# Reordering VectorE's work inside the image rounds of a four-layer convolution kernel: rests of q and k ahead of the taps, third parts one block later, weighing of the experts at block 62

### Which function is being tuned?

```python
# L0: 3x3 convolution with sign weights, summed in groups of 16 products;
#     each group is rounded and clipped to -16..15, the sum wraps to 8 bits
psum = einsum(patches.reshape(B, HW, 36, 16), sign(W))          # 36 groups
acc  = round(clip(psum / 16, -16, 15)).sum(groups)
x1   = wrap8(acc) * 16 * mean(abs(W))
# L1: self-attention over all 3136 positions, d = 8
q, k, v = wq @ x1 + bq, wk @ x1 + bk, wv @ x1 + bv
x2 = gamma * softmax(q.T @ k) @ v + x1
# L2: depthwise 3x3, batch norm, relu, channels under a threshold cut;
#     pointwise 1x1, batch norm, relu, cut again
# L3: router picks 2 of 8 experts for each image;
#     out = silu(bn(shared 1x1)) + sum of gate * bn(w2 @ silu(bn(w1 conv 3x3))) + x3
```

### What does the change do?

Three things change in VectorE's program, and nothing in any other engine's. The rests of q and k of a block come behind its clips and in front of its taps, flags and weighing, where they stood behind all of these. The third parts of the first six q and k come three blocks behind their rests instead of two; the last k and q are as before. In rounds 1 and 2 the weighing of the two experts and the gating of their biases are at blocks 62 to 64 instead of 48 to 50.

```diff
 PLANS = (
     Plan(tuple(1 + 9 * k // 5 for k in range(2 * KK)), 33, 34, 37, (39, 41), 46, 48, 50, 52, 54),
-    Plan(tuple(1 + 6 * k // 5 for k in range(2 * KK)), 23, 24, 27, (29, 31), 40, 42, 44, 46, 48),
-    Plan(tuple(1 + 6 * k // 5 for k in range(2 * KK)), 23, 24, 27, (29, 31), 40, 42, 44, 46, 48),
+    Plan(tuple(1 + 6 * k // 5 for k in range(2 * KK)), 23, 24, 27, (29, 31), 40, 42, 44, 46, 62),
+    Plan(tuple(1 + 6 * k // 5 for k in range(2 * KK)), 23, 24, 27, (29, 31), 40, 42, 44, 46, 62),
     Plan(tuple(1 + k // 2 for k in range(2 * KK)), 24, 25, 34, (37, 39), 46, 49, 51, 55, 57),
 )
...
                         l0_result(b, X1_AT[b][m])
                     for j in MAINS[b][m] if ahead else ():
                         clip(b, j)
+                    for i in QK_AT[b][m] if ahead else ():
+                        qk_left(b, i)
                     if b < 0:
                         setup(m)
                     else:
...
                             gate_biases(b)
                         if b == B - 1 and m == 12:
                             zero_pads(1)
-                    for i in QK_AT[b][m] if ahead else ():
-                        qk_left(b, i)
-                    for i in QK_AT[b][m - 2] if ahead and m > 1 else ():
+                    for i in QK_AT[b][m - 3] if ahead and m > 2 else ():
                         if i < LAST_K:
                             last_third(b, i)
                     if ahead and LAST_K in QK_AT[b][m]:
```

### What does the profiler show before the change?

How to read it: one execution, slowest core, us unless ns; L and a number is a source line. 1 busy time by engine, 2 the same in 40 slices (tenths; PEclk the granted TensorE clock), 3 DMA queues, 4 the chain that set the end, 5 groups by cost and what they waited for, 6 DMA issues and landing times.

```text
span 1097.5 us, 20461 instructions
## 1 busy us (share of the span) xinstructions
PE 963.5 (88%) x7128; PEld 402.9 (37%) x7128; DVE 787.0 (72%) x2006; ACT 816.5 (74%) x1971; POOL 151.0 (14%) x290
## 2 busy tenths in 40 slices
PE   0679699998777899998889899988889899999998
PEld 0336333333333233344443233344444333343333
DVE  7457699996866999968554999958554899965200
ACT  0477799997776899977775899976775899943311
POOL 0000045220000352210000352200000122210000
PEclk9979989998796899999999899999999899999999
DMA  7994006903435069022430668023420600002400
GB/s 240 288 317 125 20 1 239 289 1 87 132 107 124 1 210 305 14 69 77 122 77 9 129 230 268 1 54 86 128 76 9 130 1 1 2 2 56 96 15 15
DMA packets 97828, 113.98 MB, mean 104 GB/s; under 512 B 8430, under 2 KB 93950, under 8 KB 97726
## 3 DMA queue, kind: packets, MB, share of 16 engines
q1 hardware_dynamic: 95264, 109.79, 35.6%
q10 hardware_dynamic: 2462, 2.89, 0.8%
HBM read 51.12 MB, written 48.11 MB: 90 GB/s over the span
## 4 chain that ended last, share of the span: by engine, by line
ACT 37%; PE 34%; issue 15%; DVE 10%; DMA 1%; SPq 1%; POOL 0%; DVEq 0%; ACTq 0%; POOLq 0%
ACT probs L696 26%; PE acc L1018 12%; PE work L848 6%; ACT rounded L673 5%; PE acc L917 3%; DVE probs L1287 3%; PE acc L862 2%; ACT probs L680 2%; PE acc L1012 2%; PE acc L1034 2%; PE work L876 2%; ACT factor L701 2%; PE work L906 2%; DVE rounded L1238 1%; DVE dw_y L1332 1%
## 5 line engine op out<-in xcount | busy, mean ns | idle before, releaser
L696 ACT ACTIVATE probs<-work,neg_max 128x448 f32<-128x448 f32 (+1 forms) x700 | 434.6, 648 | 13.2 <-DVE neg_max L1254 13.2
L1254 DVE TENSOR_REDUCE neg_max<-work 128x1 f32<-128x448 f32 (+1 forms) x700 | 393.5, 616 | 8.2 <-PE work L906 8.2
L917 PE MATMUL acc<-probs,rounded 128*64 128x448 f32 (+3 forms) x1600 | 336.3, 502 | 2.3 <-POOL rounded L628 2.2
L673 ACT ACTIVATE rounded<-work 128x784 int16<-128x784 f32 x288 | 226.4, 819 | 95.3 <-PE work L848 89.3
L906 PE MATMUL work<-k,q 96*64 96x448 bf16 x1372 | 248.5, 381 | 21.2 <-ACT probs L696 9.7
L628 POOL TENSOR_TENSOR rounded<-v_bias,v_factor 128x256 f32<-128x256 f32 (+1 forms) x200 | 108.1, 561 | 816.5 <-DVE v_factor L1271 816.5
L848 PE MATMUL work<-front,w_lhs 96*64 96x392 bf16 x1152 | 161.6, 370 | 61.4 <-DVE probs L1287 22.5
L1238 DVE TENSOR_SCALAR rounded<-rounded 128x784 bf16<-128x784 int16 x288 | 101.8, 360 | 127.7 <-ACT rounded L673 126.7
L906 PEld LDWEIGHTS work<-k,q 96*64 96x64 bf16 x1372 | 78.5, 109 | 284.3 <-ACT probs L696 272.7
L696 ACT ACTIVATION_READ_ACCUMULATOR probs<-work,neg_max 128x1 f32 (+1 forms) x700 | 154.3, 220 | 0.0
L1018 PE MATMUL acc<-x_hv,chosen 128*64 128x392 f32 x768 | 153.0, 497 | 0.7 <-DVE x_pad L1319 0.6
(11 more groups left out here) (193 smaller groups left out, 639.7 us busy)
## 6 DMA issues: line engine op xcount, KB each, us to landing
im2col<-parts SPq DMA_DIRECT2D x72, 609.0 KB, 7.7
front<-im2col SPq DMA_DIRECT2D x288, 152.2 KB, 2.8
x_hv<-x SPq DMA_DIRECT2D x24, 406.0 KB, 8.4
front<-x SPq DMA_DIRECT2D x8, 406.0 KB, 8.5
out<-shared SPq DMA_DIRECT2D x32, 98.0 KB, 2.2
xf<-in_x SPq DMA_DIRECT2D x6, 406.0 KB, 10.2
x_hv<-in_L_conv_w ACTq DMA_DIRECT2D x1, 2304.0 KB, 14.5
k<-in_L_conv_w ACTq DMA_DIRECT2D x1, 256.0 KB
```

Of the source, the lines that this page charges most:

```text
L673: act.activation(rounded[:, m % RING], ring_banks(b, "main", m), ACT.Copy).then_inc(round_done, 1)
L696: act.activation(probs[0:rows, odd, u], work[0:rows, energy_bank(t % TURN, u), 0:KEYS], ACT.Exp, bias=neg_max[0:rows, odd, u:u + 1], accum ...
L917: mm = pe.matmul(acc[C * h:C * h + C, s, 0:n], v_scaled[0:rows, odd, u, :], probs[0:rows, odd, u, at:at + n], start=(t == 0), stop=(t == N ...
L1254: dve.tensor_reduce(neg_max[0:rows, t % 2, u:u + 1], work[0:rows, energy_bank(t % TURN, u), 0:KEYS], AX.X, ALU.max, negate=True).then_inc( ...
```

### How long did it take before?

| what | value |
|---|---|
| time, median of 3 runs | 1099.91 us (1098.45 to 1100.39) |
| the profiled execution: its own time, and its span | 1099.43 us, 1097.5 us |
| TensorE (PE) busy, share of the span | 963.5 us, 88% |
| ScalarE (ACT) busy | 816.5 us, 74% |
| VectorE (DVE) busy | 787.0 us, 72% |
| GpSimd (POOL) busy | 151.0 us, 14% |
| granted TensorE clock, mean | 0.947 |
| chain that ended last | ACT 37%, PE 34%, issue 15%, DVE 10% |

### Did it help?

Change in run time: -0.99%.

| | before | after |
|---|---|---|
| time, median of 5 runs each | 1098.45 us (1096.98 to 1100.39) | 1088.51 us (1084.32 to 1090.29) |
| ratio of after to before | | 0.9901, 95% interval 0.9874 to 0.9928 |
| the profiled execution: time, span | 1099.43, 1097.5 us | 1084.32, 1082.4 us |
| TensorE busy | 963.5 us | 945.9 us |
| VectorE busy | 787.0 us | 786.0 us |

The kernel got 1.0% faster, three times what was forecast and outside the range. The profiled execution of after is its fastest run, 4.2 us under the median, so its trace shows more of a gain (15.1 us of span) than a typical run has. VectorE did the same work. TensorE, with the same 7128 products, was busy 17.6 us less: a part of them ran faster. The clock has two levels in the records, 2.4 GHz (granted 1.00) and 1.2 GHz (0.50), and after spent less time at the lower one.

What follows compares the result with a forecast made beforehand. The prediction took TensorE to bound the rounds that interleave first layer and convolution. Gains of 1.0 + 1.0 + 0.6 + 1.8 + 1.1 = 5.5 us at most, taken as 3.3 us, gave 1096.6 us, range 1093.8 to 1100.6.

Steps and rivals of the forecast that it cites:

- TensorE bounds the rounds, and only its waits for VectorE can shrink: Rounds interleaving first layer and experts' convolution: TensorE busy 110.5 of 125 us, VectorE 76.8; no work added or removed.
- The third part stands in front of the values, and TensorE waits for these: Waits for values shrink: 1.0 us in each of two like rounds, 0.6 in round 0, up to 1.8 in setup.
- the 0.6 us counted for round 0: Round 0: gain of 0.6 us, all that TensorE waited for values there.
- the 1.8 us counted for the setup round: Setup round: up to 2 x 0.9 = 1.8 us gained, from 2.2 us of waits for values in two places.
- Part of it comes back as waits for ScalarE's rounding: Part of the at most 5.5 us gained returns as waits for ScalarE's rounding, so 3.3 us was taken.
- The sum of 5.5 us at most: Whole kernel: 1.0 + 1.0 + 0.6 + 1.8 + 1.1 us, the most the change could gain.
- The rests gain 1.1 us in all: Rests of q and k: 0.1 us for the one behind the weighing, 1 us in all for round 0.
- The strongest way to a slower kernel: Taps and clips slide 1 us, TensorE waits for sums and y's cut: net 0.5-1 us lost in three rounds, 1102.5 us; slower 0.08.
- The weighing goes to where TensorE still convolves and costs nothing: Weighing moves to where TensorE still has convolution to do; no cost counted.

### Why was the prediction wrong?

The main cause of the gain is the third parts, which left their place right in front of the values in VectorE's program: with that part alone the kernel took 1086.1 us, ratio 0.9889 (0.9852 to 0.9927), and with the whole change 1088.5 us. A third part is VectorE's last step for a block of q or k, which nobody needed soon; the operation on the values behind it frees PSUM banks that TensorE waits for. It stood right in front of the values at 16 places, moving it three blocks behind its rest takes it away at 12, and the waits of TensorE's first-layer products for the values fell from 6.3 to 2.6 us over the kernel (to 1.4 with the third parts alone).

The move paid twice. A line fitted through 80 runs of eight variants, of their time against their time at 1.2 GHz, gives 0.194 us for each us at 1.2 GHz. By it the change is worth 6.1 us (+- 1.3) at an equal clock, and TensorE also spent on average 25 us less at 1.2 GHz (86 for 111 us of a run), worth 4.9 us. Together these are 11.0 us, the difference of the means. With the third parts moved in rounds 1 and 2 only, the kernel took 1096.2 us: 3.7 us (+- 0.8) at an equal clock, and no time at 1.2 GHz saved (113 for 111 us of a run).

Step by step:

- *TensorE bounds the rounds, and only its waits for VectorE can shrink.* The bound was right, and in round 1, at full clock before and after, the waits were most of the gain: TensorE was busy 111.0 us before and 110.6 after, the stage took 125.8 and 124.1 us. As a statement on the kernel it was wrong. TensorE's own products became faster, since its clock stayed up longer: of 17.6 us less busy time over the kernel, 5.7 us are in the setup round and 7.3 us in round 0. The term was missing from the sum, although the page of before shows the clock down in those stages (tenths of 7 in the setup round, of 7 and 6 in round 0). This is the step that failed, a term put at nothing that measured 4.9 us. The order alone, 6.1 us, would have ended at 1092.4 us from the median of before in this comparison (1098.45), or 1093.8 from the one the forecast started from (1099.91), at or under the range's lower end of 1093.8; the clock took it to 1088.5.
- *The third part stands in front of the values, and TensorE waits for these.* The mechanism was right, the size for rounds 1 and 2 too small: 1.0 us for each, measured 1.63 and 1.79. In round 1 the waits for the values fell by 1.2 us; the other 0.4 us is TensorE's busy time at the same clock (111.0 to 110.6 us), which no run explains. With the third parts moved alone the waits for the values in round 1 fell from 1.7 to 0.2 us and the round lost 1.92 us. For the other rounds the terms were too large as waits: of the 0.6 us counted for round 0 nothing went (0.6 us before and after), and of the 1.8 us counted for the setup round 1.2 us did (2.2 to 1.0). The two stages got 4.05 and 4.67 us shorter, with 20.5 and 13.7 us less at 1.2 GHz, so they don't show their share of order by themselves.
- *Part of it comes back as waits for ScalarE's rounding.* None did in rounds 1 and 2: these waits were 1.8 us in each of them before, with the third parts moved, and with the whole change. In round 0 they rose from 3.1 to 4.4 us, so some did come back there. The sum of 5.5 us at most was cut to 3.3; the order alone is worth 6.1 (+- 1.3), so the cut was too deep.
- *The rests gain 1.1 us in all.* They gained nothing. VectorE was idle for ScalarE's first part before most rests, and with the rests put first alone the kernel took 1099.2 us, ratio 1.0012 (0.9996 to 1.0027), 1.1 us (+- 0.8) more than before at an equal clock. The tap slides behind the rest as forecast, and costs: TensorE's waits for the values in round 1 rose from 1.7 to 2.1 us, and rounds 1 and 2 took 0.29 us more each. The strongest way to a slower kernel that was named, taps and clips sliding behind the rests, had the sliding right, at 0.3 us in each of rounds 1 and 2 where it put 0.5 to 1 us a round; but TensorE's longer waits in round 1 were for the values, not for the sums that it named (1.6 us before and with the rests first).
- *The weighing goes to where TensorE still convolves and costs nothing.* Right: moved alone it gave 0.9995 (0.998 to 1.0011).

That the clock is a cause and not only a companion is shown by work added to the kernel before. Six short products in each of 13 waits of the setup round and of round 0, which write a bank that nobody reads, with VectorE's order untouched, made it 7.4 us faster (1091.3 us, ratio 0.9924, 0.9896 to 0.9952). Round 0 went from 102.1 us with 47.8 us at 1.2 GHz to 97.8 us with 14.3. With the same products added to both orders, the distance between them shrank from 10 to 6.3 us (5.9 us by the ratios to the kernel before on each one's chip), about what order has at an equal clock.

The attention stages, where nothing was changed, gave another 3.0 of the 15.1 us between the two traces. Each has a stretch at 1.2 GHz near its start. VectorE's row maxima there wait for TensorE; over the kernel before, and then after, their rows on the page are:

```profile
L1254 DVE TENSOR_REDUCE neg_max<-work 128x1 f32<-128x448 f32 (+1 forms) x700 | 393.5, 616 | 8.2 <-PE work L906 8.2
```

```profile
L1254 DVE TENSOR_REDUCE neg_max<-work 128x1 f32<-128x448 f32 (+1 forms) x700 | 392.7, 616 | 5.8 <-PE work L906 5.7
```

These waits fell from 8.2 to 5.8 us. Attention 2 and 3 had 6.8 us at 1.2 GHz for 10.2, which fits; attention 1 lost 0.83 us with 10.2 in both traces, where the slow stretch ended 11.6 us into the stage before and 10.2 us after. Other traces go the same way for attention 1: 118.8 us with the stretch ending 10.0 us into the stage (third parts alone), 119.6 us with 11.6 (weighing late alone). That the place of the stretch makes that difference is argued, not shown.

What exactly lets the clock fall stays open. In the trace of before it fell at 70 us, after waits of 1.45 and 0.42 us; in the trace of after the same place has waits of 1.39 and 0.42 us, and it did not fall. TensorE spent less time at 1.2 GHz where its waits were filled with products (111 to 74 us of a run on average), and where the third parts were moved (to 85 us), but whether a single stretch falls can't be told from the waits ahead of it.

### What carries over to other kernels?

In a ring of buffers, look in the consumer's program for what stands directly in front of the operation that frees a buffer: a third part of 0.9 us that nobody needed soon cost the kernel some 6 us at 12 places, at an equal clock. Moving an operation forward gains nothing if its input isn't there yet; it turns the filler behind it into idle time, here 0.3 us a round. Where the granted clock is under 1 in a stage whose length TensorE helps to set, add a term for the clock to the sum and to the range: each us at 1.2 GHz less was worth about 0.2 us here, and a few useless products in TensorE's waits are a cheap test of it.

### What did the runs show of the hardware?

- Added TensorE work made the kernel faster: 78 products more, 15.5 us of TensorE's busy time, and 7.4 us less time.
- The same program differs from run to run in its mean clock, 0.939 to 0.955 over 33 runs of the kernel before, and in its time with it, 1103.3 us at 0.939 to 1094.9 us at 0.955. The Trainium skill says of the slow start of a kernel, in "TensorE: Matmul & The Clock Gate", section "What's actually happening", that it is "run-variable"; these runs show the same for slow stretches in the middle of one.
- The clock also fell where TensorE had no long pause: in the trace of before, in the 14 us ahead of the fall at 285 us, it ran at full clock, was busy 10.4 us, and its longest wait was 2.1 us.
